# The residual additions of the last block's feed-forward: from VectorE to GpSimd

**Profiler page.** One profiled execution on the slowest core, in us unless ns is written; L12 is line 12 of the kernel. 1 busy time (PEld: TensorE's weight loads), 2 busy tenths in 40 slices (PEclk: granted clock), 3 DMA queues, 4 the chain that ended last, 5 costly groups with the idle time before them and its releaser, 6 DMA issues. The chain is left out here.

```text
span 479.0 us, 7263 instructions; the slowest of 8 cores (472.5 to 479.0 us)
## 1 busy us (share of the span) xinstructions
PE 421.0 (88%) x2701; PEld 320.1 (67%) x2701; DVE 285.2 (60%) x618; ACT 185.0 (39%) x368; POOL 58.2 (12%) x69
## 2 busy tenths in 40 slices
PE   1899988985997999899998999799989998879973
PEld 0377876774787865546967776566679987668541
DVE  4697788887487675463234306544034416995896
ACT  3558406422511321135510204343112232994595
POOL 7330091000000000022400000300000000220021
PEclk9999998998898999999669899999989999999997
DMA  8600000150017374047990070034667630000002
GB/s 220 210 2 0 2 0 1 38 156 1 1 50 221 90 193 128 9 152 202 270 342 4 20 182 2 0 133 198 208 138 161 132 93 14 2 1 1 1 18 85
DMA packets 29658, 44.13 MB, mean 92 GB/s; under 512 B 5336, under 2 KB 25720, under 8 KB 29048
## 3 DMA queue, kind: packets, MB, share of 16 engines
q1 hardware_dynamic: 28600, 42.42, 31.3%
q10 hardware_dynamic: 1024, 1.25, 0.9%
HBM read 27.27 MB, written 16.39 MB: 91 GB/s over the span
## 5 line engine op out<-in xcount | busy, mean ns | idle before, releaser
L163 PE MATMUL psum<-small_consts 128*128 128x320 f32 x228 | 69.6, 453 | 12.6 <-DMA small_consts<-small_in 10.4
L550 PE MATMUL psum<-stream_high,wconv_high 128*98 128x392 f32 (+1 forms) x184 | 62.7, 341 | 6.4 <-DVE stream_low L791 6.4
L163 PEld LDWEIGHTS psum<-small_consts 128*128 128x128 f32 x228 | 42.7, 195 | 31.5 <-DMA small_consts<-small_in 10.4
L550 PE MATMUL psum<-stream_low,wconv_high 128*98 128x392 f32 (+1 forms) x184 | 61.5, 334 | 0.0
L550 PE MATMUL psum<-stream_high,wconv_low 128*98 128x392 f32 (+1 forms) x184 | 61.3, 333 | 0.0
L550 PEld LDWEIGHTS psum<-stream_high,wconv_high 128*98 128x98 f32 x184 | 32.0, 174 | 16.1 <-DVE stream_low L791 9.3
L550 PEld LDWEIGHTS psum<-stream_high,wconv_low 128*98 128x98 f32 x184 | 31.8, 173 | 3.2
L550 PEld LDWEIGHTS psum<-stream_low,wconv_high 128*98 128x98 f32 x184 | 31.9, 173 | 3.0
L1929 POOL CAST hq<-act 128x448 fp8e5<-128x448 f16 x14 | 10.1, 722 | 149.7 <-DVE act L2134 119.0
L1701 PE MATMUL psum<-colin,m 128*128 128x192 f32 x112 | 21.6, 349 | 2.7 <-DMA colin<-turn 2.7
L1795 DVE SCALAR_TENSOR_TENSOR hid<-psum,attend_consts 128x384 f32<-128x384 f32 x28 | 13.6, 547 | 15.6 <-PE psum L1663 15.6
(11 more groups left out here) (288 smaller groups left out, 834.0 us busy)
## 6 DMA issues: line engine op xcount, KB each, us to landing
turn<-rowf SPq DMA_DIRECT2D x6, 768.0 KB, 3.3
band<-image SPq DMA_DIRECT2D x20, 224.0 KB, 4.0
colin<-turn SPq DMA_DIRECT2D x12, 336.0 KB
m<-m_in SPq DMA_DIRECT2D x1, 3584.0 KB, 21.9
image<-prob SPq DMA_DIRECT2D x18, 196.0 KB
ma<-ma_in SPq DMA_DIRECT2D x1, 1624.0 KB, 24.1
band<-image SPq DMA_DIRECT2D x8, 176.0 KB, 3.9
band<-taps_in SPq DMA_DIRECT2D x1, 1372.0 KB, 12.2
```

Source lines behind the costliest of these rows:

```text
L163: nc.tensor.matmul(out[:, 0:WARM_COLS], s.k["ident"][:, :], s.small_consts[:, 0:WARM_COLS], start=True, stop=True)
L550: last = nc.tensor.matmul(ps(key)[0:2 * TAPS, 0:2 * pairs * QV], wconv[w][:, first:first + 2 * TAPS], rows if pairs == QC else rows[:, :, ...
```

**Old kernel.**

| what | value |
|---|---|
| time before, median of 2 runs | 480.5 us (478.92 to 482.09) |
| the profiled execution's own time | 480.82 us |
| its span, slowest core | 479.0 us |
| spans of the 8 cores | 472.5 to 479.0 us |
| PE, DVE, ACT, POOL busy over the span | 88%, 60%, 39%, 12% |
| mean granted clock of the 8 cores | 0.953 to 0.964 of full speed |

**Reference program.**

```python
def _qlinear(x, W, b):
    y = q_acc(jnp.einsum('bsk,nk->bsn', q_mul(x), q_mul(W)))   # q_mul: 5+2 bits, q_acc: 5+10 bits
    return q_acc(y + q_mul(b))
def _ffn(x, W1, b1, W2, b2):
    h = jax.nn.relu(_qlinear(x, W1, b1))                       # 96 -> 384
    return _qlinear(h, W2, b2)                                 # 384 -> 96
...
t = t + _L2_attn_ref(_ln_t(t), ...)
t = t + _L2_ffn_ref(_ln_t(t), L2_ffn_W1, L2_ffn_b1, L2_ffn_W2, L2_ffn_b2)
t = t + _L3_attn_ref(_ln_t(t), L3_attn_Wqkv, L3_attn_bqkv, L3_attn_Wff, L3_attn_bff)
t = t + _L3_ffn_ref(_ln_t(t), L3_ffn_W1, L3_ffn_b1, L3_ffn_W2, L3_ffn_b2)
```

**Patch.** GpSimd had a loop with one cast per chunk. It now walks the list of the lags as the other engines do, with its cast and with `join`, which VectorE no longer has. The operands, the order of the sums and the semaphores are the same. Some lags are changed: `cast_pool`, which had no effect before (0), gets a place; in layer 2 `turn2`, `square2`, `sum2`, `std2` and `scale2` come 0.1 to 0.2 of a chunk later in the list.

```diff
--- before.py
+++ after.py
@@ -1841,11 +1841,11 @@
 
 
 LAG_2 = {"inv2": 0, "add": .25, "turn1": 1.9, "square1": 1.8, "sum1": 2.1, "std1": 2.25, "scale1": 2.3, "back1": 3.5,
-         "leave1": 3.75, "ff1": 4.45, "round1": 4.4, "bias1": 4.7, "cast_dve": 5.1, "cast_act": 5.95, "cast_pool": 0,
-         "ff2": 7.05, "round2": 7, "lift": 7.15, "join": 7.35, "turn2": 8.75, "square2": 8.7, "sum2": 9.05, "std2": 9.35,
-         "scale2": 9.6, "back2": 12.45, "leave2": 12.1}
+         "leave1": 3.75, "ff1": 4.45, "round1": 4.4, "bias1": 4.7, "cast_dve": 5.1, "cast_act": 5.95, "cast_pool": 5.0,
+         "ff2": 7.05, "round2": 7, "lift": 7.15, "join": 7.35, "turn2": 8.95, "square2": 8.9, "sum2": 9.25, "std2": 9.45,
+         "scale2": 9.7, "back2": 12.45, "leave2": 12.1}
 LAG_3 = {"attend": 0, "place": 0, "turn1": 2.35, "square1": 1.7, "sum1": 2.4, "std1": 2.25, "scale1": 2.75, "back1": 3.4,
-         "leave1": 3, "ff1": 4.1, "round1": 3.5, "bias1": 4.55, "cast_dve": 4.85, "cast_act": 5, "cast_pool": 0, "ff2": 6.6,
+         "leave1": 3, "ff1": 4.1, "round1": 3.5, "bias1": 4.55, "cast_dve": 4.85, "cast_act": 5, "cast_pool": 4.8, "ff2": 6.6,
          "round2": 6.45, "lift": 7.3, "join": 7.4}
 
 
@@ -1922,13 +1922,24 @@
 
             @block.gpsimd
             def _(pool):
-                for n in range(2 * NCH):
+                def cast(n):
                     pool.wait_ge(act1_ready, NFT * n + on_pool + 1)
                     if n >= 2:
                         full(pool, ("ff2", n - 2))
                     nc.gpsimd.tensor_copy(hq[n % 2][:, on_pool, :], act1[n % 2][:, on_pool, :],
                                           saturate=False).then_inc(hq_pool, 1)
+
+                def join(n):
+                    x = chunk(s.x_cols if n < NCH else s.x, n)
+                    pool.wait_ge(lifted, n + 1)
+                    nc.gpsimd.tensor_tensor(x, x, out2[n % 2][:, :], ALU.add).then_inc(added, 1)
+
+                work = {"cast_pool": cast, "join": join}
+                for stage, n in LATE_ORDER:
+                    if stage in work:
+                        work[stage](n)
                 pool.wait_ge(hq_pool, 2 * NCH)
+                pool.wait_ge(added, 2 * NCH)
 
             @block.tensor
             def _(pe):
@@ -2148,11 +2159,6 @@
                     nc.vector.tensor_scalar(out2[n % 2][:, :], sum2[n % 2][:, :], k[f"fb2_{layer_of[n]}"][:, 0:1], None,
                                             ALU.add).then_inc(lifted, 1)
 
-                def join(n):
-                    x = chunk(s.x_cols if n < NCH else s.x, n)
-                    dve.wait_ge(lifted, n + 1)
-                    nc.vector.tensor_tensor(x, x, out2[n % 2][:, :], ALU.add).then_inc(added, 1)
-
                 def out(key, rows, tile):
                     full(dve, key)
                     nc.vector.tensor_copy(tile, ps(key)[0:rows, 0:tile.shape[1]]).then_inc(emptied(key), 1)
@@ -2173,7 +2179,7 @@
 
                 work = {"add": add, "place": place, "sum1": lambda n: total("1", n), "sum2": lambda n: total("2", n),
                         "scale1": lambda n: scale("1", n), "scale2": lambda n: scale("2", n), "bias1": bias1,
-                        "cast_dve": cast, "lift": lift, "join": join, "products": products}
+                        "cast_dve": cast, "lift": lift, "products": products}
                 for stage, n in LATE_ORDER:
                     if stage in work:
                         work[stage](n)
```

**Effect.** Run time went up by 1.2%.

| | time, median | ratio to before, 95% interval |
|---|---|---|
| before | 481.9 us | |
| changed | 487.2 us | 1.012 (1.0081 to 1.0158) |

The kernel became slower by 1.2%, some 5.3 us by the medians; the forecast was 477.3 us.

The account below looks back on a forecast made before the run. The prediction took VectorE and ScalarE to share the limit in the last block, from about 404 us on. Its terms, 1.5 + 2.5 - 0.8, gave about 3.2 us less: 477.3 us, range 474.3 to 480.6.

Parts of the forecast that it names:

- the relief of VectorE: Last block: 14 additions of 618 ns, 8.7 us in all, leave VectorE; net about 3.2 us less time.
- The relief in layer 2: Layer 2's chain: two to three additions of 0.62 us each count, 1.2 to 1.8 us less, 1.5 in the sum.
- The relief in layer 3: Layer 3, VectorE nearly full: about four of the six additions ahead of the last count, 2.5 us less.
- the longer last one: End of the chain before the store: last addition takes 1.2 to 1.4 us on GpSimd plus a handover, 0.8 us more.
- its slower case: GpSimd and VectorE disturb each other: additions near 2 us, casts late to the second product, 0.25 us a chunk lost, 484 us.
- become the limit: Last block: GpSimd needs about 2 us a chunk, less than the chunk's 3.5 to 4.5 us, so doesn't limit.
- The price of one addition on GpSimd: Each 96x448 addition moved to GpSimd: 1.16 to 1.57 us, scaled per column from 128x392 f32 additions.

**Why the prediction was wrong: the lags were no detail, and VectorE got nothing for its free time.**

477.3 us were forecast, 3.2 us less than before; the kernel takes 487.2, some 5.3 us more. The main cause of the slowdown is the new order of stages, which came with the move: with the additions left on VectorE and only the new lags, the kernel took 1.0074 (1.0038 to 1.011) of the time before, 3.6 us more; with the additions on GpSimd and the old lags it took 1.004 (1.0009 to 1.0072), 1.9 us more; the two together, as changed, 1.012. So two steps of the forecast failed: it had no term for the order (3.6 us), and the relief of VectorE that it counted on (3.2 us less in all) came out as a loss of 1.9: in layer 3 GpSimd's additions held VectorE's f16 operations up, and in layer 2 nothing was gained. The two causes are not independent. With the new lags and only one column of each addition done on GpSimd, the kernel took 1.0029 (0.9997 to 1.0062) of the time before: a late scaling costs less when VectorE has less to do ahead of it.

Two stretches are used below. "Layer 2" runs from the start of VectorE's first addition to `x_cols` to the start of its first `place` (the first addition to `x`), "layer 3" from there to the end of the last `join`.

**The missing term: the order.** The sum had no term for the lags of layer 2. They are 0.1 to 0.2 of a chunk and look harmless, but they decide ties and near ties. The second norm's scaling of chunk 0 (`scale2`) came to the very place of the bias of chunk 5 (`bias1`) and so behind it, three operations later. Two of TensorE's steps need a PSUM bank that this scaling empties: the second product of chunk 3 that of chunk 0, and the centring product of chunk 3 (`turn2`) that of chunk 1. These waits were 0.8 and 0.7 us before and are 2.2 and 2.1 us on the slowest core now. From the start of layer 2 to the end of the second wait it was 427.70 - 399.1 = 28.6 us before and is 431.96 - 400.9 = 31.1 us now. With the new lags alone and the additions on VectorE, layer 2 took 49.2 us (median of the cores) where it took 45.2. Moving `scale2` alone made the kernel take 1.0048 (1.002 to 1.0077) of the time before.

The clock then added to it. Behind the second wait, after a stretch of 2 us in which TensorE was busy for 0.04 us, the granted clock fell towards half, its lower level of 1.2 GHz (windows of the changed kernel's slowest core):

```profile
430.00:432.00 2.00, 0.04 (x1) 0.07 (x1) 1.97 (x6) 1.24 (x3) 0.82 (x2) 1.00 0.00 0
432.00:434.00 2.00, 2.00 (x11) 1.66 (x12) 1.56 (x5) 0.87 (x3) 1.03 (x1) 0.59 0.00 0
434.00:436.00 2.00, 2.00 (x13) 1.83 (x12) 0.80 (x2) 1.51 (x4) 0.47 (x1) 0.56 0.03 8
436.00:438.00 2.00, 2.00 (x21) 1.80 (x20) 0.73 (x2) 1.09 (x3) 0.56 (x1) 1.00 0.00 0
```

And this is where TensorE has no slack: from here to layer 3 its own chain sets the time. The chain that ended last, after (start us, us, what), and the same four steps before:

```profile
431.96 1.43 PE psum L1968 x8
433.39 1.12 PE psum L2020 x3
434.51 0.75 PE psum L1990 x4
435.25 1.00 PE psum L1998 x8
```

```profile
427.70 1.00 PE psum L1957 x8
428.69 0.57 PE psum L2009 x3
429.26 0.39 PE psum L1979 x4
429.65 0.69 PE psum L1987 x8
```

4.30 us against 2.65: 1.65 us for the clock. With the 2.5 us of the late scaling this is the 4.1 us that layer 2 is longer on this core (49.4 against 45.3).

**The relief in layer 2.** The prediction took 1.2 to 1.8 us for two or three additions there. With the old order and the additions on GpSimd, layer 2 took 45.4 us against 45.2: nothing was gained. The prediction did see that ScalarE is full there and that TensorE's chain follows; it had not reckoned that the bias operations would get longer (461 ns in that kernel, 371 before). TensorE no longer waited for the scaling there (0.8 and 0.7 us before), but 0.6 to 0.7 us in two waits for GpSimd's additions, which `turn2` needs. How much of the relief each of these ate is open, as no run had the old order with GpSimd free. With the new order GpSimd's additions did cost time in layer 2: it took 49.4 us as changed, 46.3 with only one column of each addition done, and 49.8 when a spare addition of full size, which nothing waits for, was put behind each such column.

**The relief in layer 3, and the blocking.** The prediction took 2.5 us for four additions less 0.8 us for the longer last one, and kept the disturbance between GpSimd and VectorE for its slower case. Layer 3 became 1.1 us longer instead (32.3 against 31.2). Up to the start of the last addition it took 30.6 us before and 31.3 as changed. With only one column of each addition done on GpSimd that was 29.6 us: the relief with its handovers, with GpSimd nearly free, is 1.0 us and not 2.5. The other 1.7 us (31.3 - 29.6) are VectorE held up: the spare additions made it 31.4, 1.8 us more than with one column alone. The last addition's own length adds 0.4 us (1.03 against 0.62). The timeline of the changed kernel shows VectorE held up (start us, us, engine, line; VectorE first, then GpSimd):

```profile
473.95 2.10 DVE L2145 TENSOR_SCALAR act<-sum,small_consts 128x448 f16<-128x448 f16 x3
...
480.45 1.01 DVE L2159 TENSOR_SCALAR out<-sum,small_consts 96x448 f16<-96x448 f16 x1 [0.99 <-ACT sum L2094]
```

```profile
474.11 1.07 POOL L1935 TENSOR_TENSOR x<-x,out 96x448 f32<-96x448 f32 x1 [1.43 <-DVE out L2159]
475.12 0.56 POOL L1929 CAST hq<-act 128x448 fp8e5<-128x448 f16 x1
...
479.29 2.04 POOL L1935 TENSOR_TENSOR x<-x,out 96x448 f32<-96x448 f32 x2 [0.88 <-DVE out L2159]
```

The `lift` at 480.45, 330 ns by the median, starts while GpSimd adds and ends at 481.46, just behind the end of the addition at 481.33. Of the three bias operations from 473.95 on, the one that started at 474.2 took 1.61 us: it stood until GpSimd had ended the addition and the cast behind it at 475.68.

The Trainium skill, SBUF — State Buffer, section "Who interferes with whom", says that VectorE and GpSimd share a pair of ports, held for a whole instruction by whichever starts first, and counts `tensor_scalar` and casts in their two-port modes among VectorE's operations that need it, and `tensor_reduce` among those that never do. The trace agrees: bias 371 to 475 ns, reduction 546 and 545. The Trainium skill, Perfetto Trace Analysis, section "Optimizing Scalar/DVE Operations", warns that moving work between these two might not help; here the move alone cost 0.4%.

**What held, and what was off in size.** GpSimd did not become the limit (4.43 of 8 us busy at most in the stretches read). The price of one addition on GpSimd was put at 1.16 to 1.57 us and was 1.03 to 1.05. The longer last addition was put at 0.8 us and cost 0.5: 0.4 for its length, and 0.09 us of handover behind the last `lift` where it was 0.03. The slower case had the right pair of engines, but the wrong victim: it had GpSimd's additions grow to 2 us and its casts come late, 0.25 us a chunk. The additions stayed at 1.03 to 1.05 us, no wait of TensorE or VectorE for GpSimd stands in the changed kernel's profile on any core, and it was VectorE's own f16 operations that stood still.

**What to carry to other kernels.**

Where all engines walk one list, a small shift of a lag is a change of its own: write out each engine's order before and after, look for swaps ahead of a stage that empties a PSUM bank or feeds the engine with the next long chain, and price them apart from the main edit. Before work is given to GpSimd, list VectorE's operations in the same stretch: fast f16 operations from SBUF to SBUF may stand for as long as GpSimd's instructions run (1.61 us instead of 0.33 here), so the freed time must exceed that. A cheap test is a spare operation on tiles of its own that nothing waits for.

**What was not expected of the hardware.**

- The same program with the same order took 47.4 to 50.6 us in layer 2 on the eight cores of one execution, where before all took 45.2 or 45.3. On the slowest core the granted clock fell behind the wait of 2.1 us, into TensorE's own chain. On the core with 47.4 us it fell behind the wait of 2.2 us: TensorE came back at 423.48, the clock was 0.96 over 422.30:424.30 and 0.50 over 424.30:426.30. TensorE then worked more slowly where it would have waited, and the next wait was 0.2 us instead of 2.1. The metric is the slowest of eight cores, so this spread costs more than its mean. Why the clock fell at a different wait on each core was not settled.
- One f16 bias operation of 0.33 us took up to 1.61 us, the time of GpSimd's addition and cast back to back. GpSimd's own cast did not get slower with the move (722 ns before, 679 after).
